# Norm factor and biases ahead of the bounds, and the first value chunk weighed by VectorE

### What is the reference?

```python
def wkv_scan(w, u, k, v):                  # over 3136 tokens, per channel, rescaled by a running maximum
    no = max(o, u + kt)
    y = (exp(o - no) * p + exp(u + kt - no) * vt) / (exp(o - no) * q + exp(u + kt - no))
    no2 = max(w + o, kt)
    p, q, o = exp(w + o - no2) * p + exp(kt - no2) * vt, exp(w + o - no2) * q + exp(kt - no2), no2

def _L1(x):                                # 96 channels, 56 x 56 pixels as tokens
    k, v, r = x @ Wk.T, x @ Wv.T, x @ Wr.T
    h = sigmoid(r) * 0.5 * (scan_forward(k, v) + scan_backward(k, v))
    h = layernorm(h) * ln_g + ln_b
    return h @ Wo.T

x = x + depthwise_3_5_7(groupnorm(x))      # 32 channels each with 3x3, 5x5, 7x7
x = x + _L1(groupnorm(x))                  # 32 groups of 3 channels, all pixels
```

### What does the change do?

The factor 1/std is computed by ScalarE ahead of the bounds' roots, and both in two steps with a semaphore count each. TensorE multiplies out the biases first (semaphore `s_kvr`), then keys 0 and values 0 of image 0, and only then image 0's bounds; four filler matmuls stand where a convolution part of image 1 stood, and that part stands behind the bounds. For images 1 to 3 the bounds' matmuls come just before the biases'. VectorE copies the biases in one step and takes the bounds in another. In image 0, chunk 0 is weighed by VectorE between its key scan and its value scan; chunks 1 to 6 stay with ScalarE and GpSimd.

```diff
+FIRST_BY_POOL = 1
 ACT_ORDER
-    to.0.11 windows.1.4-6 scale2.0 high.1.2 windows.1.7-8 biased.0.0 exp.0.0 high.1.3 biased.0.1 exp.0.1
+    to.0.11 windows.1.4-6 scale2.0 high.1.2 windows.1.7-8 exp.0.0 high.1.3 biased.0.1 exp.0.1
 POOL_ORDER
-    mask.1.0 low.0.5 low.1.0 mask.1.1 low.1.1 mask.1.2-3 low.1.2 weigh.0.0-3 low.1.3 weigh.0.4 mask.1.4 weigh.0.5
+    mask.1.0 low.0.5 low.1.0 mask.1.1 low.1.1 mask.1.2-3 low.1.2 weigh.0.1-3 low.1.3 weigh.0.4 mask.1.4 weigh.0.5
 PE_ORDER
     convolve.0.8-9 scales.1 convolve.0.10-15 parts.0.0-1 convolve.1.0 mean2.0 output.0 filler.0.28 square2.0
-    convolve.1.1 values.0.0 bias.0 keys.0.0 convolve.1.2 values.0.1 keys.0.1 values.0.2 keys.0.2 convolve.1.3
+    filler.0.36-39 bias.0 keys.0.0 values.0.0 bounds.0 convolve.1.1-2 values.0.1 keys.0.1 values.0.2 keys.0.2 convolve.1.3
...
-    convolve.1.15 filler.0.29 scales.2 parts.1.0-1 mean2.1 square2.1 convolve.2.0 bias.1 keys.1.0 convolve.2.1
+    convolve.1.15 filler.0.29 scales.2 parts.1.0-1 mean2.1 square2.1 convolve.2.0 bounds.1 bias.1 keys.1.0 convolve.2.1
 DVE_ORDER
-    means2.0 norms2.0 output.0 weights2.0 bias.0 scan.0.0 stats1.2.0 scan.0.1 stats1.2.1 sums.0.0 scan.0.2 add.1.0
+    means2.0 norms2.0 output.0 weights2.0 bias.0 scank.0.0 weigh.0.0 scanv.0.0 bounds.0 stats1.2.0 scan.0.1 stats1.2.1 sums.0.0 scan.0.2 add.1.0
...
             def scale2(b):
+                act.wait_ge(s_var2, b.count(1, 1))
+                act.activation(log_var2[:, 0:1], small2[:, 1:2], ACT.Ln, bias=gn_eps[0:C, 0:1]).then_inc(s_log2, 1)
+                act.wait_ge(s_log2, b.count(2, 1))
+                act.activation(rsq2[:, 0:1], log_var2[:, 0:1], ACT.Exp, scale=-0.5).then_inc(s_rsq2, 1)
                 act.wait_ge(s_squares, b.count(1, 1))
-                act.wait_ge(s_var2, b.count(1, 1))
-                act.activation(log_var2[:, 0:1], small2[:, 1:2], ACT.Ln, bias=gn_eps[0:C, 0:1])
                 act.activation(log_var2[:, 1:], squares2[:, :], ACT.Ln, bias=tiny[:, 0:1]).then_inc(s_log2, 1)
-                act.wait_ge(s_log2, b.count(1, 1))
-                act.activation(rsq2[:, :], log_var2[:, :], ACT.Exp, scale=-0.5).then_inc(s_rsq2, 1)
+                act.wait_ge(s_log2, b.count(2, 2))
+                act.activation(rsq2[:, 1:], log_var2[:, 1:], ACT.Exp, scale=-0.5).then_inc(s_rsq2, 1)
...
-            def bias_and_bounds(b):
+            def biases(b):
                 pe.wait_ge(s_wg, b.count(1, 1))
+                for i in range(3):
+                    last = pe.matmul(small2[:, 4 + i:5 + i], wg[:, b.half, i * C:(i + 1) * C], negm2[:, 0:1],
+                                     start=True, stop=True)
+                last.then_inc(s_kvr, 1)
+
+            def bounds(b):
                 pe.wait_ge(s_norms, b.count(1, 1))
-                for i in range(3):
-                    pe.matmul(small2[:, 4 + i:5 + i], wg[:, b.half, i * C:(i + 1) * C], negm2[:, 0:1],
-                              start=True, stop=True)
+                if b.r == 0:
+                    pe.wait_ge(s_bias, 1)
...
                 wait(pe, s_th, b.count(NCH))
-                if o > 0 and b.r in WEIGHED_BY_POOL:
-                    pe.wait_ge(s_vbias, NCH * WEIGHED_BY_POOL.index(b.r) + o)
+                if weighed_by_pool(b, o - 1):
+                    pe.wait_ge(s_vbias, o - FIRST_BY_POOL)
                 else:
                     wait(pe, s_ev, b.count(NCH, o))
-                project(b, 1, chunk_in(b, o), v_ps, s_v, block_row if b.r in WEIGHED_BY_POOL else raster)
+                project(b, 1, chunk_in(b, o), v_ps, s_v, block_row if weighed_by_pool(b, o) else raster)
...
-                dve.wait_ge(s_rsq2, b.count(1, 1))
+                dve.wait_ge(s_rsq2, b.count(2, 1))
                 wait(dve, s_th, b.count(NCH, -NCH))
                 dve.tensor_scalar(wg[:, b.half, :], wt[:, :], rsq2[:, 0:1], None, ALU.mult).then_inc(s_wg, 1)
+                dve.wait_ge(s_rsq2, b.count(2, 2))
...
-            def bias_and_bounds(b):
+            def take_biases(b):
+                dve.wait_ge(s_kvr, b.count(1, 1))
+                dve.tensor_copy(kvr_bias[:, b.half, :], small2[:, 4:7]).then_inc(s_bias, 1)
+
+            def bounds(b):
                 dve.wait_ge(s_small, b.count(1, 1))
-                dve.tensor_copy(kvr_bias[:, b.half, :], small2[:, 4:7]).then_inc(s_bias, 1)
...
+            def scan_keys(n, g):
                 if g < NU:
-                    have = chunks_before(n, g) + len(unit_chunks(n, g))
-                    dve.wait_ge(s_ek, n.count(NCH, have))
-                    dve.wait_ge(s_ev, n.count(NCH, have))
+                    dve.wait_ge(s_ek, n.count(NCH, chunks_before(n, g) + len(unit_chunks(n, g))))
...
+                one_scan(n, g, den, ek, s_q)
+
+            def scan_values(n, g):
+                if g < NU:
+                    dve.wait_ge(s_ev, n.count(NCH, chunks_before(n, g) + len(unit_chunks(n, g))))
+                one_scan(n, g, num, ev, s_p)
```

More of the change, by code:

```diff
@@ L288 @@
     convolve.3.0 variance.0.6 convolve.3.1 project.0.5 parts.2.0 convolve.3.2 parts.2.1 receptance.1.2-4
-    centre.1.0 receptance.1.5-6 mean2.2 variance.1.0 residual.0.6 square2.2 convolve.3.3-4 bias.2 keys.2.0
+    centre.1.0 receptance.1.5-6 mean2.2 variance.1.0 residual.0.6 square2.2 convolve.3.3-4 bounds.2 bias.2 keys.2.0
     values.2.0 convolve.3.5 keys.2.1 centre.1.1 values.2.1 project.0.6 convolve.3.6 variance.1.1 values.2.2
@@ L296 @@
     receptance.2.2-4 parts.3.1 receptance.2.5-6 mean2.3 centre.2.0 square2.3 residual.1.6 project.1.6 values.3.0
-    variance.2.0 bias.3 keys.3.0 residual.2.0 centre.2.1 keys.3.1 project.2.0 keys.3.2 variance.2.1 values.3.1
+    variance.2.0 bounds.3 bias.3 keys.3.0 residual.2.0 centre.2.1 keys.3.1 project.2.0 keys.3.2 variance.2.1 values.3.1
     keys.3.3 centre.2.2 values.3.2 variance.2.2 values.3.3 residual.2.1 centre.2.3 project.2.1 keys.3.4
@@ L309 @@
     stats2.0.1 add.0.2 stats2.0.2 add.0.3-4 stats2.0.3-4 place.0.0 add.0.5 stats2.0.5 place.0.1 aggregate.0
-    means2.0 norms2.0 output.0 weights2.0 bias.0 scan.0.0 stats1.2.0 scan.0.1 stats1.2.1 sums.0.0 scan.0.2 add.1.0
+    means2.0 norms2.0 output.0 weights2.0 bias.0 scank.0.0 weigh.0.0 scanv.0.0 bounds.0 stats1.2.0 scan.0.1 stats1.2.1 sums.0.0 scan.0.2 add.1.0
     scan.0.3-4 stats1.2.2 scan.0.5 add.1.1 scan.0.6 add.1.2 stats2.1.0 sums.0.1-2 negate1.2 sums.0.3 stats2.1.1
     add.1.3 sums.0.4 means1.2 sums.0.5-6 stats2.1.2 add.1.4 stats2.1.3-4 place.1.0 scan.0.7 add.1.5 stats2.1.5
-    place.1.1 scan.0.8 aggregate.1 scan.0.9 means2.1 norms2.1 sums.0.7-8 weights2.1 scan.0.10-12 stats1.3.0 bias.1
+    place.1.1 scan.0.8 aggregate.1 scan.0.9 means2.1 norms2.1 sums.0.7-8 weights2.1 scan.0.10-12 stats1.3.0 bias.1 bounds.1
     sums.0.9 stats1.3.1-2 sums.0.10-11 scaled.0.0 weigh.1.0 add.2.0 scan.0.13 weigh.1.1 scan.1.0 weigh.1.2
@@ L318 @@
     place.2.0 sums.1.8 stats2.2.4 add.2.5 stats2.2.5 scaled.0.6 place.2.1 scan.1.10-11 aggregate.2 scan.1.12
-    sums.1.9 means2.2 norms2.2 sums.1.10 weights2.2 sums.1.11 scan.1.13 bias.2 add.3.0 scaled.1.0 weigh.2.0
+    sums.1.9 means2.2 norms2.2 sums.1.10 weights2.2 sums.1.11 scan.1.13 bias.2 bounds.2 add.3.0 scaled.1.0 weigh.2.0
     scan.2.0 weigh.2.1 scan.2.1 sums.1.12-13 scaled.1.1 sums.2.0 weigh.2.2 scan.2.2 stats2.3.0 sums.2.1 weigh.2.3
@@ L323 @@
     scan.2.9 add.3.3 stats2.3.3 add.3.4 place.3.0 scaled.1.6 scan.2.10 stats2.3.4 add.3.5 stats2.3.5 place.3.1
-    scan.2.11 aggregate.3 sums.2.8 means2.3 norms2.3 sums.2.9 weights2.3 sums.2.10 scan.2.12 scaled.2.0 bias.3
+    scan.2.11 aggregate.3 sums.2.8 means2.3 norms2.3 sums.2.9 weights2.3 sums.2.10 scan.2.12 scaled.2.0 bias.3 bounds.3
     scan.2.13 sums.2.11 weigh.3.0 scan.3.0 scaled.2.1 weigh.3.1 scan.3.1 weigh.3.2 sums.2.12 scaled.2.2 sums.2.13
@@ L455, in preact_conv_wkv @@
         s_link2 = sem("s_link2"); s_wg = sem("s_wg"); s_norms = sem("s_norms")
-        s_small = sem("s_small"); s_bias = sem("s_bias"); s_bnd = sem("s_bnd"); s_worst = sem("s_worst")
+        s_kvr = sem("s_kvr"); s_small = sem("s_small"); s_bias = sem("s_bias"); s_bnd = sem("s_bnd"); s_worst = sem("s_worst")
         s_xc = sem("s_xc"); s_xm = sem("s_xm"); s_vbias = sem("s_vbias")
@@ L578, in block_row, with weighed_by_pool @@
             return ring[:, img.slot, :].rearrange("c (q i j) -> c q i j", q=PHASES, i=BI)[:, :, j, :]
+        def weighed_by_pool(b, o):
+            return b.r in WEIGHED_BY_POOL and o >= FIRST_BY_POOL
         def in_tail(n, t):
@@ L867, in weigh @@
                 pool.wait_ge(s_ek, b.count(NCH, o + 1))
-                pool.wait_ge(s_vbias, NCH * WEIGHED_BY_POOL.index(b.r) + o + 1)
+                pool.wait_ge(s_ev, b.count(NCH, o))
+                pool.wait_ge(s_vbias, o + 1 - FIRST_BY_POOL)
                 pool.tensor_tensor(ev[0:C, at], ev[0:C, at], ek[0:C, at], ALU.mult).then_inc(s_ev, 1)
@@ L1118, in guarded @@
                 square2(n)
-                bias_and_bounds(n)
+                bounds(n)
+                biases(n)
```

(29 more changed lines are left out.)

### What did one profiled run look like?

The page is one execution under the profiler, slowest core; times in us unless marked ns, Lnnn a source line. Parts: engine busy times, 40 slices in busy tenths (PEclk is TensorE's granted clock), DMA queues, the critical chain, the costliest instruction groups (busy, mean ns, idle before and its releaser), DMA issues. The chain is left out here.

```text
span 323.3 us, 5147 instructions; the slowest of 8 cores (316.4 to 323.3 us)
## 1 busy us (share of the span) xinstructions
PE 287.2 (89%) x1600; PEld 173.0 (54%) x1600; DVE 284.7 (88%) x441; ACT 220.0 (68%) x409; POOL 166.9 (52%) x191
## 2 busy tenths in 40 slices
PE   5799998999958999989999999999898987747893
PEld 5699996577746645556766535457332322212230
DVE  3784443899999999999999999999999999989983
ACT  4269455665785675885899687568777688590982
POOL 0034462483196695868694685818097772142300
PEclk9859999999965799999999999999999999595998
DMA  7950435113352002122221010113100010000022
GB/s 175 305 159 7 140 107 191 43 28 113 90 150 107 2 23 76 31 91 67 73 74 34 2 55 21 49 37 93 49 21 21 22 43 23 21 18 4 1 85 74
DMA packets 14914, 22.04 MB, mean 68 GB/s; under 512 B 2336, under 2 KB 11552, under 8 KB 14880
## 3 DMA queue, kind: packets, MB, share of 16 engines
q1 hardware_dynamic: 14064, 21.03, 21.9%
q10 hardware_dynamic: 816, 0.60, 0.7%
HBM read 12.00 MB, written 4.82 MB: 52 GB/s over the span
## 5 line engine op out<-in xcount | busy, mean ns | idle before, releaser
L1355 DVE TENSOR_TENSOR_SCAN states<-decay_ps,states,terms 96x448 f32<-96x448 f32 x96 | 103.9, 1127 | 0.8
L1017 PE MATMUL conv_ps<-planes,wmat_hi 128*128 128x196 f16 x576 | 80.4, 253 | 0.0
L1017 PE MATMUL conv_ps<-planes,wmat_lo 128*128 128x196 f16 x288 | 72.8, 253 | 0.0
L1365 DVE SCALAR_TENSOR_TENSOR states<-terms,eu,states 96x896 f32<-96x896 f32 x56 | 64.0, 1166 | 0.1
L1017 PEld LDWEIGHTS conv_ps<-planes,wmat_hi 128*128 128x128 f16 x576 | 53.8, 99 | 18.0 <-issue 16.7
L880 POOL TENSOR_TENSOR yfirst<-states 96x448 f32<-96x448 f32 x28 | 32.9, 1183 | 43.4 <-ACT states L770 23.4
L882 POOL TENSOR_TENSOR states<-states 96x448 f32<-96x448 f32 x26 | 34.2, 1318 | 34.2 <-ACT states L770 34.2
L1023 PE MATMUL k_ps<-ring,wg 96*96 96x448 f32 x88 | 43.6, 578 | 2.9 <-ACT th L762 2.6
L1023 PE MATMUL v_ps<-ring,wg 96*96 96x448 f32 x80 | 43.4, 626 | 2.3 <-DMA ring<-xpix 1.2
L768 ACT ACTIVATE states<-states 96x448 f32<-96x448 f32 x56 | 31.7, 565 | 7.2 <-DVE states L1365 7.1
L861 POOL TENSOR_TENSOR planes<-xwin,planes 128x496 f16<-128x496 f32 (+2 forms) x24 | 27.9, 1166 | 12.1 <-ACT planes L735 12.0
(11 more groups left out here) (139 smaller groups left out, 446.0 us busy)
## 6 DMA issues: line engine op xcount, KB each, us to landing
xpix<-in_pix_dram SPq DMA_DIRECT2D x12, 392.0 KB, 5.4
out_dram<-res SPq DMA_DIRECT2D x28, 168.0 KB, 1.9
ring<-xpix SPq DMA_DIRECT2D x42, 98.0 KB
xwin<-in_win_dram SPq DMA_DIRECT2D x4, 496.0 KB, 3.8
xwin<-in_win_dram SPq DMA_DIRECT2D x4, 480.0 KB, 4.5
xwin<-in_win_dram SPq DMA_DIRECT2D x4, 464.0 KB, 4.7
ring<-xpix ACTq DMA_DIRECT2D x6, 98.0 KB
terms<-in_taps_dram SPq DMA_DIRECT2D x1, 320.0 KB, 8.8
```

What stands on the lines that cost most here:

```text
L1017: last = pe.matmul(conv_ps[t % 2][:, side * PLANE:(side + 1) * PLANE], tap, view[:, bh:bh + BI, bw:bw + BJ], start=(at == 0), stop=(at == ...
L1355: dve.tensor_tensor_scan(state[:, buf(n, g), skip:size], aw.broadcast_to([C, size - skip]), pixels(term, n, g, 1, skip), first, ALU.mult, ...
L1365: dve.scalar_tensor_tensor(both, pixels(terms, n, g, pair=True), eu[:, 0:1], both, ALU.mult, ALU.add).then_inc(s_sums, 1)
```

### How long did it take before?

| | before |
|---|---|
| median of 3 runs | 322.11 us |
| profiled execution, its own time | 325.14 us |
| its span (slowest core) | 323.3 us, cores 316.4 to 323.3 us |
| PE busy | 287.2 us (89%), granted clock 0.927 on that core |
| DVE busy | 284.7 us (88%) |
| ACT busy | 220.0 us (68%) |
| POOL busy | 166.9 us (52%) |

### What was expected?

VectorE was taken to bound the kernel from image 0's first scans on: 2.0 us ahead, less 0.4 for bounds, cut by TensorE's 0.9 us delay to 0.7 off 322.1, giving 321.4 us; 8 in 10 between 319.8 and 322.9.

### What happened to the run time?

The edit saved 0.81% of the run time.

| | before | after |
|---|---|---|
| median in the comparison | 324.26 us, 19 runs (322.01 to 336.99) | 321.57 us, 19 runs (318.74 to 322.05) |
| ratio after to before | | 0.9919, 95% interval 0.9901 to 0.9937 |
| profiled execution, slowest core | 323.3 us | 319.6 us, cores 314.6 to 319.6 us |
| VectorE busy | 284.7 us | 284.5 us |

The change makes the kernel 0.8% faster, 2.6 us of 324 (2.0 to 3.2). The median of before is 2 us higher here than in the first three runs, so the ratio is the measure; it is taken from the fast runs of each kernel.

The account below looks back on a forecast made before the run.

Parts of the forecast that it names:

- VectorE is busy from its first scan nearly to the end, so what moves its work earlier reaches the end: From 57.84 us, image 0's first scans, VectorE is nine tenths busy nearly to the end; earlier scans can shorten the whole.
- The first chunk's scans end 2.0 us earlier: Image 0, chunk 0: value scan ends at about 57.9 instead of 59.9 us, 2.0 us ahead; bounds behind it take 0.4 back.
- The second value chunk comes 0.9 us later, and so does all that TensorE feeds: Image 0: a convolution part ahead moves the second value chunk's matmul from 56.63 to about 57.5 us; TensorE's later supply, 0.9 later.
- 0.4 to 1 us of the lead stays, 0.7 in the sum: Image 0's 1.6 us lead shrinks to 0.4 or 0.5, perhaps 1 where TensorE catches up; 0.7 us off the total.
- the slack of the fourth weighing: Image 0: fourth weighing ended at 66.16, its scan began at 67.47; 1.3 us of slack, less 0.9, leaves 0.4 of lead.
- Images 1 to 3 only swap small products, nothing: In images 1 to 3 only small products change places; no gain or loss was counted.
- 321.4 us: Whole kernel: predicted time, 0.7 us off 322.1 us; within 1% of before with chance 0.90.
- The strongest way to slower, image 1's convolution ending 0.9 us later: Rival: the moved part delays image 1's convolution, norm and keys beyond VectorE's lead; 323.0 us, no chance of its own given.

### Why was the prediction right in its range and wrong in its reason?

**The main cause of the gain** is a wait that the change moved in passing. The changed `scan` no longer waits for a chunk's weighed values ahead of its key scan. Eleven times in images 1 to 3 VectorE had weighed that chunk in the instruction directly in front, and the key scan had to wait for its completion; the distance fell from 0.76 to 0.59 us each time, 1.9 us in all. With that wait alone moved, in the kernel before, the ratio was 0.9896 (0.9813 to 0.9979); with it put back in the changed kernel it was 1.0025 (0.9984 to 1.0066). From image 1's first scan to the start of image 3's other direction, the two kernels with that wait ahead of the key scan took 155.4 us and the four without it 153.1 to 153.2.

- *VectorE is busy from its first scan nearly to the end, so what moves its work earlier reaches the end:* right from image 1 on as far as image 3's other direction, and not in image 0. VectorE's steps from image 1 on have next to no waits that a page shows, and each 0.17 us taken out there was kept. In image 0 one VectorE instruction, the placing of image 1's first statistics, just ahead of the scans of the other direction, ends 0.28 to 0.29 us behind the end of one of GpSimd's, on all 8 cores of all six kernels traced (before, changed and four variants). So VectorE left image 0's first direction when GpSimd let it, even where its scans had begun 2.7 us earlier.
- *The first chunk's scans end 2.0 us earlier:* right in the median of the 8 cores, 10.07 us behind the aggregation of the statistics before and 8.09 after. On the profiled core, from whose rows it was worked out, it was 2.7, since that core's `ring` had been late.
- *The second value chunk comes 0.9 us later, and so does all that TensorE feeds:* right. In the median its product moved from 6.79 to 7.66 us behind the aggregation, and image 1's convolution ended at 39.83 instead of 38.96: 0.87 us both times. With chunk 0 weighed by ScalarE and GpSimd again it was 0.68 instead of 0.87, so 0.2 comes through VectorE's weighing and the rest through the new order of biases and convolution parts; between those two no run divides it.
- *0.4 to 1 us of the lead stays, 0.7 in the sum:* wrong, none of it does. The first sum of two scans still starts 0.7 us earlier. But ScalarE and GpSimd carry TensorE's 0.87 us along, GpSimd's instruction ahead of the other direction moves from 37.60 to 38.45 us, and VectorE, held until it ends, starts that direction 0.9 us behind the kernel before. The forecast subtracted the 0.9 us once, from the slack of the fourth weighing, and let VectorE run free behind it. With only the wait put back ahead of the key scans, the rest of the change gave a ratio of 1.0025 (0.9984 to 1.0066) where the forecast needed 0.998.
- *Images 1 to 3 only swap small products, nothing:* this is the step that failed most. It was put at nothing and is worth 1.9 us by the eleven distances. I read the diff's order lists there, and not the body of `scan`, which all images share. The row for it stood in the timeline: 0.08 us idle between two VectorE instructions of which the second needs nothing of the first.
- *321.4 us:* the measured median is 321.57, but the agreement is luck. It was reached from 322.11, and the kernel before ran at 324.26 in the comparison. The forecast was 0.7 us of gain, the measured one 2.6.
- *The strongest way to slower, image 1's convolution ending 0.9 us later:* that happened, 0.87 us, and it is what the argued part of the change comes to: 0.7 us lost by image 3's other direction (224.28 against 223.61 us with the wait put back). The moved wait hid it.

The tail stays partly open. From image 3's other direction to the flag it took 42.3 us before and 40.8 after, and 41.7 with the wait put back in the changed kernel. (The flag is one of VectorE's last instructions, 7.7 us ahead of the end in the median core.) There the sigmoids wait for TensorE, and the tail goes with TensorE's clock. The two stretches from the start of that direction to the last sigmoid, core 1, before and after (length, busy time of PE, PEld, DVE, ACT and POOL, granted clock, DMA share, GB/s):

```profile
267.80:279.30 11.50, 8.95 (x16) 3.25 (x15) 11.50 (x14) 7.46 (x12) 1.13 (x1) 0.70 0.05 15
```

```profile
268.90:277.60 8.70, 7.17 (x19) 2.47 (x18) 8.70 (x11) 7.62 (x13) 2.23 (x2) 1.00 0.06 20
```

The granted clock was 0.70 of full speed in the first and 1.00 in the second, 2.8 us apart. These are the extremes: the median length on the 8 cores is 11.3 us before and 9.9 after. Over the 48 cores of the six kernels traced this clock and the tail go together:

| granted clock of the stretch | cores | tail |
|---|---|---|
| 1.00 | 9 | 38.8 to 39.1 us |
| 0.83 | 17 | 40.6 to 41.2 us, one of 42.8 |
| 0.69 to 0.75 | 22 | 41.4 to 42.5 us |

On core 1 of the kernel before, the clock was at the lower of its two levels, 1.2 of 2.4 GHz, from 272 to 278 us. Of the 16 cores of the two kernels with the wait ahead of the key scan, 14 are in the last row; of the 32 of the four kernels without it, 8. So part of the tail comes with the moved wait as well. Why the clock falls earlier or later was not tried. That the changed kernel reaches the tail earlier is no sufficient reason: with an additional wait for older values in the changed kernel, VectorE reached it 1.8 us later than in the changed kernel, 5 of 8 cores were granted 1.00, the tail was the shortest (39.0 us), and the flag came as early. So of the 3.2 us that the changed kernel is ahead at the flag, 1.6 are there at image 3's other direction, where the moved wait accounts for them, and the other 1.6 come with the tail's clock, whose cause stays open.

### What carries over to other kernels?

On an engine that is never idle, look at waits for its own last instruction: place a wait directly ahead of the instruction that reads the data, and put an independent instruction between producer and consumer. Search such pairs by distance from start to start, since gaps of 0.1 us print no bracket and don't move a busy share. In a diff, read the helper that every stage runs ahead of the order list of one stage, because 0.17 us eleven times outweighed 2.7 us once. And take a step's time from all cores before building on one: the profiled core, the slowest, was the one whose `ring` came late.

### What did the hardware show that I had not expected?

**A wait on the same engine.** A weighing and the scan behind it overlap by 0.08 us when the scan doesn't wait for the weighing (0.59 from start to start, 0.67 for the weighing), and stand 0.08 apart when it does. The Trainium skill, "VectorE: DVE Perf Modes", section "The DRAIN you can't avoid", says that a chain of eight copies took 13.88 us with a semaphore behind each and behind the last alone, so that the semaphore costs nothing extra. The traces here differ for a weighing from PSUM with a scan behind it: the wait cost 0.17 us each of eleven times, in both kernels that have it against the four that don't, and the measurement decides.

**VectorE held up by GpSimd.** A VectorE instruction of 0.29 us took 1.97 when it began 0.11 us behind one of GpSimd, and it was held through GpSimd's following instructions as well. Another, ahead of image 0's other direction, ended 0.28 to 0.29 us behind the end of GpSimd's on every core of six kernels, whether it had begun 0.3 us or 0.8 us behind its start, and so passed a delay of TensorE on to VectorE. The Trainium skill, "SBUF — State Buffer", section "Terms", describes a port pair that the two engines share and one of them holds for a whole instruction, while the other is blocked. The trace agrees in kind; that the blocked one didn't get in between GpSimd's instructions is what this trace shows.

**The start differs between cores.** In the profiled execution of before, image 0's statistics were aggregated at 49.11 us on core 0 and at 44.24 on core 1. Windows of the start, core 0 and then core 1 (columns as above):

```profile
10.00:20.00 10.00, 8.01 (x51) 6.30 (x50) 8.07 (x25) 1.53 (x5) 0.37 (x1) 0.67 0.99 309
```

```profile
10.00:20.00 10.00, 8.21 (x68) 7.14 (x68) 7.36 (x23) 5.28 (x12) 2.16 (x6) 1.00 0.98 311
```

Core 0's clock was granted at 0.67 there, core 1's at full speed. It is so for all 8 cores: three were granted 1.00 and aggregated at 44.2 to 44.7 us, five 0.61 to 0.67 and aggregated at 47.3 to 49.1. This 4.9 us between cores is larger than the whole change, so spans alone would have hidden it; with a common zero, steps of 0.2 us can be read.
